# Grouped convolution with context, dense layer and LoRA on one core: x scales at the end of a step, and the last low half of y ahead of two output evacuations

**Trace summary.** The page is one execution under the profiler, slowest core; times in us unless marked ns, Lnnn a source line. Parts: engine busy times, 40 slices in busy tenths (PEclk is TensorE's granted clock), DMA queues, the critical chain, the costliest instruction groups (busy, mean ns, idle before and its releaser), DMA issues.

```text
span 1820.9 us, 23406 instructions
## 1 busy us (share of the span) xinstructions
PE 1637.9 (90%) x8808; PEld 819.6 (45%) x8808; DVE 1197.6 (66%) x2101; ACT 373.1 (20%) x480; POOL 43.3 (2%) x86
## 2 busy tenths in 40 slices
PE   8598988888988888988889988889888889888899
PEld 5244444444544444544444444445444445444454
DVE  5698776766676766666766766656767666667661
ACT  3462221211221211211121211111212112111110
POOL 1211000000000000000000000000000000000000
PEclk9799999999999999999999999999999999999999
DMA  5911111110111110111111111111111101111111
GB/s 228 292 48 70 47 70 47 69 66 36 59 69 46 69 67 36 58 69 46 69 58 35 69 46 69 69 36 56 69 46 69 61 33 67 63 53 69 49 38 52
DMA packets 28101, 121.56 MB, mean 67 GB/s; under 512 B 3632, under 2 KB 5936, under 8 KB 22960
## 3 DMA queue, kind: packets, MB, share of 16 engines
q1 hardware_dynamic: 27504, 120.12, 18.5%
q10 hardware_dynamic: 576, 1.16, 0.2%
HBM read 87.11 MB, written 34.16 MB: 67 GB/s over the span
## 4 chain that ended last, share of the span: by engine, by line
issue 86%; PE 5%; DVE 4%; POOL 1%; ACT 1%; DMA 1%; POOLq 1%; DVEq 0%; ACTq 0%
PE out_ps L959 2%; PE out_ps L965 2%; PE out_ps L961 2%; DVE wst L640 1%; DMA bst<-in_lb 1%; ACT wst L458 1%; POOL amax L388 1%; DVE bsel L668 1%; POOLq L387 0%; DVE amax L545 0%; PE conv_ps L939 0%; DVE xsp L588 0%; DVE yy_mem L596 0%; DVE yy_mem L604 0%; DVE yy_mem L607 0%
## 5 line engine op out<-in xcount | busy, mean ns | idle before, releaser
L959 PE MATMUL out_ps<-wst,yt_mem 128*128 128x512 f16 x1984 | 609.3, 389 | 137.4 <-DVE yt_mem L615 135.8
L961 PE MATMUL out_ps<-wst,yt_mem 128*128 128x512 f16 x1984 | 606.8, 388 | 0.0
L965 PE MATMUL out_ps<-wst,yt_mem 128*128 128x512 f16 x1984 | 602.5, 386 | 0.0
L961 PEld LDWEIGHTS out_ps<-wst,yt_mem 128*128 128x128 f16 x1984 | 197.1, 99 | 250.4 <-issue 26.9
L959 PEld LDWEIGHTS out_ps<-wst,yt_mem 128*128 128x128 f16 x1984 | 160.8, 98 | 303.7 <-DVE wst L656 144.0
L604 DVE SCALAR_TENSOR_TENSOR yy_mem<-yy_mem,yb 128x256 f32<-128x256 f32 x240 | 105.5, 481 | 214.1 <-ACT yy_mem L413 214.1
L965 PEld LDWEIGHTS out_ps<-wst,yt_mem 128*128 128x128 f16 x1984 | 160.4, 98 | 181.4 <-issue 10.3
L588 DVE SCALAR_TENSOR_TENSOR xsp<-yy_mem,scl,xsp 128x1024 f16<-128x1024 f32 x120 | 154.0, 1283 | 74.2 <-ACT xsp L406 74.2
L406 ACT ACTIVATE xsp<-yy_mem,scl 128x1024 f16<-128x1024 f32 x120 | 137.8, 1149 | 296.1 <-DVE yy_mem L584 296.1
L413 ACT ACTIVATE yy_mem<-conv_ps,es 128x512 f32<-128x512 f32 x120 | 82.4, 687 | 527.2 <-PE conv_ps L939 525.9
L939 PE MATMUL conv_ps<-xsp,g_sp 128*128 128x256 f16 x1440 | 177.1, 273 | 10.1 <-DVE xsp L588 6.1
(11 more groups left out here) (96 smaller groups left out, 857.2 us busy)
## 6 DMA issues: line engine op xcount, KB each, us to landing
xq<-in_xq SPq DMA_DIRECT2D x32, 1026.5 KB, 4.9
wst<-in_xr SPq DMA_DIRECT2D x62, 512.0 KB, 3.7
out<-wst SPq DMA_DIRECT2D x62, 512.0 KB, 2.6
wst<-in_wt SPq DMA_DIRECT2D x8, 2048.0 KB, 15.8
bst<-b_parts_scratch SPq DMA_DIRECT2D x18, 64.0 KB, 8.9
yy_mem<-in_xr SPq DMA_DIRECT2D x2, 512.0 KB, 4.4
out<-yy_mem SPq DMA_DIRECT2D x2, 512.0 KB, 2.6
xsp<-in_g SPq DMA_DIRECT2D x1, 768.0 KB, 5.4
```

What stands on the lines that cost most here:

```text
L959: nc.tensor.matmul(out_ps[:, c, :], yh, w_part(c, k, 0), start=(k == 0), stop=False)
L961: nc.tensor.matmul(out_ps[:, c, :], yh, w_part(c, k, 1), start=False, stop=False)
L965: nc.tensor.matmul(out_ps[:, c, :], yl, w_part(c, k, 0), start=False, stop=False)
```

**Starting point.**

| what | value |
|---|---|
| time, median of 3 runs | 1834.08 us (1833.91 to 1837.48) |
| profiled execution, span | 1820.9 us |
| PE (TensorE matmul) busy | 1637.9 us, 90% |
| DVE (VectorE) busy | 1197.6 us, 66% |
| ACT (ScalarE) busy | 373.1 us, 20% |
| POOL (GpSimd) busy | 43.3 us, 2% |
| mean granted TensorE clock | 0.959 |

**Reference program.**

```python
# x (32, 128, 2048) f32; weight (128, 32, 9); W (2048, 2048); lora_A (3, 16, 2048); lora_B (3, 2048, 16)
y = lax.conv_general_dilated(x, weight, (1,), padding=[(4, 4)],
                             dimension_numbers=('NCH', 'OIH', 'NCH'), feature_group_count=4)
y = y + einsum('nd,od->no', cond, c_weight)[:, :, None] + bias[None, :, None]
z = einsum('bsd,od->bso', y, W) + ffn_bias
lo = einsum('bsr,bor->bso', einsum('bsd,brd->bsr', y, A[adapter]), B[adapter])
out = x + z + where(use_lora, lo, 0)
```

**Patch.** In a step, `x_scales` of image n+2 moves from directly behind its `x_max` to behind the evacuation of output chunks 0 and 1. The last `low_y` of image n+1 moves ahead of that evacuation. Step 1 (`first`) keeps its order: its low halves are made on GpSimd.

```diff
                 if ahead and not first:
                     x_max(n + 2, par)
-                    x_scales(n + 2, par, n + X_PMAX)
                 if more:
                     conv_out(n + 1, nxt, 3)
+                if more:
+                    low_y(n + 1, nxt, 3, first)
                 chunk_out(n, par, 0)
                 chunk_out(n, par, 1)
-                if more:
-                    low_y(n + 1, nxt, 3, first)
                 if first:
                     x_max(n + 2, par)
+                if ahead:
                     x_scales(n + 2, par, n + X_PMAX)
-                if ahead:
                     combine_x(n + 2, 0)
                     low_x(n + 2, par, 0)
```

**Effect.** New time over old: 0.8913, so faster.

The changed kernel takes 1634.65 us (median; 1633.43 to 1636.44) beside 1833.99 us before (median of four runs, 1830.25 to 1837.48). The ratio is 0.8913, with a 95% interval of 0.8899 to 0.8928. The gain is 199.3 us; the forecast was 1638 us, range 1620 to 1664.

A forecast was written before the change was run, and what follows sets the result against it. TensorE, busy 90% of the span, was taken to bound the kernel. From 1834.1 us, 136 us of waits and 63 us of lower clock come off, giving 1635; small waits make it 1638 us, range 1620 to 1664.

The forecast's parts named there:

- The wait would go: At 28 step boundaries, TensorE's whole 4.85 us wait for VectorE's last low half of y disappears, saving 136 us.
- The bound: At the step's end, even all 5.49 us of VectorE work from 1048.3 ends at 1053.8, before TensorE's own end at 1054.93.
- The clock would come back: After each boundary's idle stretch TensorE runs at a lower clock, losing about 2.25 us a step; 28 boundaries return 63 us.
- VectorE would have room for the late scales: In the new step, delayed scales, x combination and low_x end 4.4 us after its start; the first conv stands 11 us in.
- 3 us of small waits at the boundaries: Small waits newly uncovered at the boundaries, the loop's jump among them, add a few microseconds, taking 1635 to 1638 us.

**Why the prediction was right.**

The main cause: VectorE stood still for the GpSimd reduction of an image two steps ahead, while the last work that TensorE's next step needs lay behind it in program order. With only the scales moved behind that work the kernel took 1634.51 us, with the full change 1634.65 us, beside 1830.82 us and 1833.99 us for the kernel before.

- **The wait would go.** Right. Before, TensorE waited 28 times for the last low half, 135.8 us; after, none of these waits is left. The bound was that even scales, conv evacuation, two output evacuations and low half together (5.49 us) would end 1.1 us ahead of TensorE's own end; without the scales they ended 1.2 us ahead of the next step's first matmuls (905.32 and 906.53). That the delay from maximum to scales is what set the boundary is shown by moving the maximum alone: 1.9 to 2.0 us earlier, it cut the wait by 2.0 us a boundary (135.8 to 80.0 us).
- **Size of that term.** Forecast 136 us; the wait was worth some 140 to 144 us. A kernel with the wait kept but TensorE kept busy in it with unused matmuls took 1782.39 us; to the 1634.51 us without the wait it is 147.9 us, less the 4.2 us that the unused matmuls added behind image 30, where TensorE had no wait: 143.7 us. The idle time of the profile runs from the modelled end of the last matmul, 0.16 us later than that matmul would have let the next one start: the first pair after the gap starts 5.31 us behind the last one (1054.34 to 1059.65), in unbroken work 0.43 us, so 4.88 us are lost where 4.72 us are listed. That is 4.5 us in 28 boundaries. Counted in this way the wait is 140.4 us in the kernel before and 142.5 us in the one with the unused matmuls; some 1 us stays unassigned.
- **The clock would come back.** Right in kind, too large in size. Forecast 63 us; the unused matmuls gave back 48.4 + 4.2 = 52.6 us, and as they left the wait 2 us longer, the clock was worth 53 to 55 us. TensorE's busy time agrees: 1637.9 us before, 1584.3 us after, 53.6 us less. The term was taken from the mean granted clock of a whole step (0.96), and that mean also counts a low clock while TensorE idles, where it costs nothing. It is there in some idle stretches and not in others:

```profile
1054.93:1059.65 4.72, 0.00 (x1) 0.01 (x1) 4.62 (x10) 0.63 (x1) 0.00 (x0) 0.75 0.00 0
...
1110.36:1115.25 4.89, 0.00 (x1) 0.01 (x1) 4.79 (x12) 0.63 (x1) 0.00 (x0) 1.00 0.00 0
```

Summed over the 28 boundaries of the profiled execution, what the granted clock lacks to 1.00, times the length, is 12.5 us inside the idle stretches and 50.6 us in the 7.5 us behind them, together the 63 us of the forecast. By the Trainium skill, "TensorE: Matmul & The Clock Gate", section "Part 1: The HAM clock gate", the engine's default is the throttled state and activity releases it. The trace agrees: behind the idle stretch the clock was 0.51, at about the same place with TensorE kept busy 1.00.
- **The total is nearer than its terms, by luck.** By these runs the wait was forecast some 8 us too small and the clock some 10 us too large, and 3 us of small waits were added that did not come: 136 + 63 - 3 = 196 us was forecast. The 143.7 + 52.6 = 196.3 us of these runs is no second confirmation, as the two are parts of one difference, 1830.82 less 1634.51 us. The 199.3 us of the change was measured beside other runs of the kernel before, whose median was 3.2 us longer (1833.99 us).
- **VectorE would have room for the late scales.** Right. The low half of the next x ended 4.8 us into the new step (4.4 us forecast), the first conv evacuation started 1.2 us after ScalarE had its part ready (920.67 and 919.49), and at the second one VectorE was again the one that waited, 4.77 us. The four convolutions of the loop's steps hold TensorE up nowhere.
- **3 us of small waits at the boundaries** were added for the loop's jump and the like. They did not come: the next step's matmuls start 0.43 us behind the last, as in unbroken work.
- **The low half moved ahead of the evacuations** was treated as one with the scales. It brings nothing measurable: without it the time is the same (1634.51 us), and by itself it made the kernel slower, 1856.6 us beside 1830.82 us. TensorE waits for both the low half and the evacuations, so their order can't shorten the wait, and in the new order VectorE stands 0.69 us for ScalarE's high half, which the evacuations had covered.

**What to carry to other kernels.**

Where an engine works in program order, look for the instruction that waits for a slow helper and ask who needs its result and when: here a result needed only for the next x blocked 28 times the work needed at once. Send the request early, put the work with the nearest deadline next, and read the result last. When TensorE idles at a boundary, price the wait and the lower clock behind it apart, and take the clock's loss from the stretch in which it works, not from a mean that holds the idle time.

**What the runs showed of the hardware that was not expected.**

A shorter idle stretch of TensorE cost less clock, and unevenly. With the maximum of x taken 2 us earlier the waits were 2.7 to 3.3 us long. Behind 14 of the 28 the clock stayed at 1.00 for the next 5 us, behind the other 14 it was 0.66 to 0.73. The length of the wait alone does not decide it: the clock was lower behind one of 2.66 us and full behind one of 2.94 us. What decides it is not shown. Behind the waits of 4.7 to 5.1 us in the kernel before it was low every time. Executions of the kernel with the shorter waits went from 1740.36 to 1760.58 us, in step with their mean granted clock:

| time, us | mean granted clock |
|---|---|
| 1740.36 | 0.976 |
| 1749.09 | 0.972 |
| 1756.56 | 0.966 |
| 1760.58 | 0.965 |

The kernel before varies too, from 1827.13 us at 0.956 to 1833.69 us at 0.951, and its profiled execution had 0.959. Without such waits the time is steady: 1633.43 to 1636.44 us at 0.989 to 0.991.

GpSimd's reduction of one value per partition shows only 0.38 us of busy time, but its end lies 6.6 to 6.9 us behind the maximum that it reads (ready at 1047.28, reduced at 1053.87 before; 899.14 and 905.99 after), and VectorE read the result 0.15 us after that end. Its two instructions before, and after:

```profile
1047.37 0.19 POOL L386 TENSOR_TENSOR xmax<-pmax,zero 128x1 f32<-128x1 f32 x1 [49.70 <-DVE pmax L557]
1053.49 0.38 POOL L388 PARTITION_ALL_REDUCE amax<-xmax  x1 [5.93 <-issue]
...
899.22 0.19 POOL L386 TENSOR_TENSOR xmax<-pmax,zero 128x1 f32<-128x1 f32 x1 [41.75 <-DVE pmax L557]
905.61 0.38 POOL L388 PARTITION_ALL_REDUCE amax<-xmax  x1 [6.20 <-issue]
```

The busy time of a helper says little about how long its reader will stand.
